# Moving the shared experts of three token tiles behind the routed experts in a fused attention and mixture-of-experts kernel

## Chip, cores and metric

The kernel runs on one core of a Trainium2 chip. The metric is the device time of one execution in microseconds (us). It is written in a language in which each engine has its own instruction queue, in the order of the program text, and engines wait for each other through counting semaphores.

## The reference

64 images of 3 x 64 x 64 are cut into 16 patches each, which gives 1024 tokens of 256 features. Everything is in float32.

```python
h = patches(x) @ W.T + b + pos_emb                 # 1024 x 256
h = h + attention(layernorm(h))                    # latent kv, 16 heads, 16 tokens per image
xt = layernorm(h)                                  # 1024 x 256
scores = softmax(xt @ gate_w.T)                    # 8 experts
idx = top_k(scores + gate_bias, 2)
for e in range(8):                                 # routed experts, 256 wide
    y += gate_e * ((silu(xt @ w1[e].T) * (xt @ w3[e].T)) @ w2[e].T)
z = (silu(xt @ sw1.T) * (xt @ sw3.T)) @ sw2.T      # shared experts, 512 wide
out = h + y + z
```

The shared experts need no routing: every token goes through them.

## The kernel before

**Tiles.** The 1024 tokens are 8 tiles of 128 (g = 0 to 7). The attention part is a software pipeline over the tiles. The routed experts work on 24 slot tiles of 128 rows (j = 0 to 23), gathered by expert, in six blocks of four (u = 0 to 3); the first and the last block are written out, the others are a loop.

**Shared experts of a tile g.** Six steps: `shared_up` twice (TensorE, PE, two products of 128 x 512, in banks `pj[g % 2]`; both together are `shared_up2`), `shared` on ScalarE (tanh, L475), `shared` on VectorE (two gate steps, L698 and L700, which release `sh_ok`), `shared_t` (PE, four transposes into bank 4 or 6), `shared_T` (ScalarE copies to `hsT`, releases `hsT_ok`), `shared_down` (PE, product of 128 x 256 into bank 5), and `shared_add` (VectorE adds it to `acc[:, g]`, L704, and releases `acc_ok`). Tiles 0 and 1 and the up products of 2 are worked into the last slots of attention. In a float32 product each matmul of the program stands as two in the trace.

**Routing.** Behind attention VectorE works out the top two experts and the place of each token (L724 to L805). It ends with four lane masks (L788); PE makes the routing table from them with 16 products (L1100), behind a wait on `lanes`. Then VectorE writes the row numbers (L795, L796), and GpSimd (POOL) issues one indirect gather for each slot tile (L372), four ahead. PE waits for a gather in `gathered`, transposes it into bank 0 or 1, and ScalarE and VectorE split it into a high part and a low part (`xgT`, L402 and L819).

**Expert weights** are split in the same manner into a high part (ScalarE, `high_part`, L490) and a low part (GpSimd for w1 and w3, L366; VectorE for w2, four steps, L813, `w_low2`). The first expert product waits for all of them and for `et_ok` (L805).

**What stands between routing and the experts.** The order on PE is: count products, `shared_t(2)`, `shared_up2(4)`, `shared_down(2)`, `shared_t(3)`, `shared_up2(5)`, the table, `shared_down(3)`, `shared_t(4)`, then `shared_up2(g)`, `shared_down(g - 2)`, `shared_t(g - 1)` for g = 6 and 7, `shared_down(6)`, `shared_t(7)`, the first two gathers' transposes, `shared_down(7)` and the first expert product. On VectorE a `low` part of w2 and the gate steps and the add of a tile alternate.

**A slot tile** is: `up` (six split matmuls of 128 x 512 against `we13`, L1146, recorded at L862), tanh (ScalarE, L523), two gate steps (VectorE, L824, L827), `hidden` (PE, two transposes), copy and low part of `ehT`, `down` (six matmuls against `we2`), `result` (ScalarE copies to `kc` or `ks`, `y_ok`), and a scatter to `y_rows` in HBM (GpSimd, L378). On PE `down` of slot tile j - 1 follows `hidden` of j.

**The end.** SyncE waits for the last scatters, loads `y_rows` back in four loads of two token tiles each (L312, into `blk`). For each load r VectorE adds the two expert rows (L852) and adds them to `acc` (L855); then the two tiles are written out, one from SyncE's and one from ScalarE's queue.

The helpers `product` (L862), `transposed` (L868) and `copy` (L402) record their instructions under their own lines.

Of the kernel before, what the change touches and what calls it, by code (L numbers as in the profile page):

```python
# [60 lines left out]
EPS = 1e-5  # L61
RING = 4
BLOCKS = SLOT_TILES // RING


C_ID = 0
# [67 lines left out]
def build(nc, xp, w_emb, w_qd, w_kv, w_o, w_gs, w_s2, w_e13, w_e2, rows, consts, out):  # L134
    ctx = ExitStack()
    with ctx:
# [123 lines left out]
        def heads(ap):  # L260
            return ap.rearrange("p (h j d) -> p h j d", h=HEADS, j=2)

        def shared_banks(g):


            return pj[g][0:2] if g < 2 else (at[g % 2][0], at[0][1])

        def vx_bank(u, r):

# [125 lines left out]
        def _(act):  # L395
# [76 lines left out]
            def shared(g):  # L472

                act.wait_ge(s["sh_ps"], g + 1)
                nc.scalar.activation(th[g % 2][:], pj[g % 2][0][:], ACT.Tanh, scale=0.5).then_inc(s["sh_tanh"], 1)  # L475

            def shared_T(g):
                copy(hsT[g % 2][:], shared_banks(g)[0][:], "hsT_ps", g + 1, "hsT_ok")

            slots(act, slot)  # L480

# [11 lines left out]
                high_part()  # L493
            shared(2)
            high_part()
            for g in range(3, TILES):
                shared(g)
                shared_T(g - 1)
                for _ in range(3 if g < 5 else 1 if g < 6 else 0):
                    high_part()  # L500
            shared_T(TILES - 1)

            def experts(it, first=False, last=False):
                for u in range(RING):
                    j, b = RING * it + u, u % 2
                    if first and u == 0:
                        copy(xgT[0][:, 0, :], bank[0][:, 0:D], "xgT_ps", 1, "xgT_hi")
                        copy(xgT[1][:, 0, :], bank[1][:, 0:D], "xgT_ps", 2, "xgT_hi")
                        tanh(0, 0)
                        copy(xgT[0][:, 0, :], bank[0][:, 0:D], "xgT_ps", 3, "xgT_hi")  # L510
                    if not (last and u == RING - 1):
                        tanh(j + 1, 1 - b)
                    if not (last and u >= RING - 3):
                        copy(xgT[1 - b][:, 0, :], bank[1 - b][:, 0:D], "xgT_ps", j + 4, "xgT_hi")
                    copy(ehT[b][:, 0, :], bank[4 + b][:, 0:INTER], "ehT_ps", j + 1, "ehT_hi")
                    if not (first and u == 0):
                        result(it, u - 1)
                if last:
                    result(it, RING - 1)

            def tanh(j, b):
# [12 lines left out]
            with act.Fori(2, BLOCKS - 1) as it:  # L534
                experts(it)
            experts(BLOCKS - 1, last=True)
            for g in range(1, TILES, 2):
                act.wait_ge(s["f_ok"], g // 2 + 1)
                act.dma_start(out[g * P:(g + 1) * P, :], acc[:, g, :]).then_inc(s["out_b"], 16)

        @block.vector
        def _(dve):
# [150 lines left out]
                    shared_add(1)  # L693

            def shared(g):
                u = g % 2
                dve.wait_ge(s["sh_tanh"], g + 1)
                nc.vector.scalar_tensor_tensor(hs[u][:], th[u][:], 1.0, pj[u][0][:], ALU.add, ALU.mult).then_inc(s["sh_gate"], 1)  # L698
                dve.wait_ge(s["sh_gate"], g + 1)
                nc.vector.scalar_tensor_tensor(hs[u][:], hs[u][:], 0.5, pj[u][1][:], ALU.mult, ALU.mult).then_inc(s["sh_ok"], 1)  # L700
# [102 lines left out]
            step(nc.vector.tensor_tensor(tlv, bc(end, SLOT_TILES, 1), bc(cst[:, C_TILE:C_TILE + SLOT_TILES], E, 2), ALU.is_le))  # L803
            step(nc.vector.tensor_reduce(tf[:], tlv, AX.X, ALU.add))
            nc.vector.tensor_scalar(ti[:], tf[:], float(E - 1), None, ALU.min).then_inc(s["et_ok"], 1)  # L805
            lows = iter(list(enumerate(weight_blocks()))[E:])
            for g in range(4, TILES):
                if g > 4:
                    shared(g)

                n, (w, high, low) = next(lows)
                dve.wait_ge(s["w_high"], n + 1)
                nc.vector.tensor_tensor(low, w, high.bitcast(F32), ALU.subtract).then_inc(s["w_low2"], 1)  # L813
                shared_add(g - 1)

            def low(dst, src, at, done, got):

# [12 lines left out]
            def experts(it, first=False, last=False):  # L830
                for u in range(RING):
                    j, b = RING * it + u, u % 2
                    if first and u == 0:
                        low(xgT[0], bank[0][:, 0:D], 1, "xgT_ok", "xgT_hi")
                        low(xgT[1], bank[1][:, 0:D], 2, "xgT_ok", "xgT_hi")
                        shared_add(TILES - 1)
                        hidden(0, 0)
                        low(xgT[0], bank[0][:, 0:D], 3, "xgT_ok", "xgT_hi")
                    if not (last and u == RING - 1):
                        hidden(j + 1, 1 - b)  # L840
                    if not (last and u >= RING - 3):
                        low(xgT[1 - b], bank[1 - b][:, 0:D], j + 4, "xgT_ok", "xgT_hi")
                    low(ehT[b], bank[4 + b][:, 0:INTER], j + 1, "ehT_ok", "ehT_hi")

            experts(0, first=True)
            with dve.Fori(1, BLOCKS - 1) as it:
                experts(it)
            experts(BLOCKS - 1, last=True)
            for r in range(TILES // 2):
                dve.wait_ge(yg_in[r], 16)  # L850
                sum2 = yg[r][:, :, 0, :]
                nc.vector.tensor_tensor(sum2, sum2, yg[r][:, :, 1, :], ALU.add).then_inc(s["f_add"], 1)  # L852
                dve.wait_ge(s["f_add"], r + 1)
                a2 = acc[:, 2 * r:2 * r + 2, :]
                nc.vector.tensor_tensor(a2, a2, sum2, ALU.add).then_inc(s["f_ok"], 1)  # L855

        @block.tensor
        def _(pe):
# [186 lines left out]

            def shared_up(g, n):

                u = g % 2
                if n == 0:
                    pe.wait_ge(s["xn2T_kept"], g + 1)  # L1050
                    if g < 2:
                        pe.wait_ge(s["qT_ok"], TILES - 1 + g)
                        pe.wait_ge(s["kx_ok"], 2 * (TILES - 1 + g))
                    elif g < 4:
                        pe.wait_ge(s["acc_ok"], g - 1)
                    else:
                        pe.wait_ge(s["sh_ok"], g - 1)
                m = product(pj[u][n][:], [(xn2T[:, g, k * P:(k + 1) * P], wgs[:, k, E + n * SINTER:E + (n + 1) * SINTER])
                                          for k in range(KD)])
                if n == 1:  # L1060
                    m.then_inc(s["sh_ps"], 1)

            def shared_t(g):
                pe.wait_ge(s["sh_ok"], g + 1)
                if 2 <= g < 4:
                    pe.wait_ge(s["lg_ok"], TILES - 3 + g)
                elif g >= 4:
                    pe.wait_ge(s["hsT_ok"], g - 1)
                transposed(shared_banks(g)[0], hs[g % 2], KS, "hsT_ps")

            def shared_down(g):
                pe.wait_ge(s["hsT_ok"], g + 1)
                if g > 2:
                    pe.wait_ge(s["acc_ok"], g)
                product(shared_banks(g)[1][:, 0:D], [(hsT[g % 2][:, k * P:(k + 1) * P], ws2[:, k, :]) for k in range(KS)])\
                    .then_inc(s["z_ps"], 1)

            pe.wait_ge(s["ld_emb0"], 16)
# [12 lines left out]
            shared_up2(4)  # L1091
            shared_down(2)
            shared_t(3)
            shared_up2(5)

            pe.wait_ge(s["lanes"], 3)
            for ch in range(NCH):
# [2 lines left out]
                m = nc.tensor.matmul(bank[7][:, 256:256 + 4 * SLOT_TILES], lane1[ch // 4][:, ch % 4, :],  # L1100
                                     what[:, ch * 2 * SLOT_TILES:(ch + 2) * 2 * SLOT_TILES], start=ch == 0, stop=ch == NCH - 1)
            m.then_inc(s["tab_ps"], 1)
            shared_down(3)
            shared_t(4)
            for g in range(6, TILES):
                shared_up2(g)
                shared_down(g - 2)
                shared_t(g - 1)
            shared_down(TILES - 2)
            shared_t(TILES - 1)  # L1110

            def gathered(t, u):

# [43 lines left out]
            def experts(t, first=False, last=False):  # L1157


                if first:  # L1160

                    gathered(0, 0)
                    gathered(0, 1)
                    shared_down(TILES - 1)
                    pe.wait_ge(s["w_low"], E)
                    pe.wait_ge(s["w_low2"], len(weight_blocks()) - E)
                    pe.wait_ge(s["et_ok"], 1)
# [4 lines left out]
                for u in range(RING):  # L1172
                    if u == 0:
                        w_up = up_weights(of[1])
                    if not (last and u == RING - 1):
                        up(t, u + 1, w_up)
                    if not (first and u == 0):
                        w_down = down_weights(of[u - 1])
                    if not (last and u >= RING - 3):
                        gathered(t, u + 3)  # L1180
                    if u < RING - 2 or (u == RING - 2 and not last):
                        w_up = up_weights(of[u + 2])
                    hidden(t, u)
                    if not (first and u == 0):
                        down(t, u - 1, w_down)
                if last:
                    down(t, RING - 1, down_weights(of[RING - 1]))

            experts(0, first=True)
            with pe.Fori(RING, SLOT_TILES - RING, RING) as t:  # L1190
# [76 lines left out]
```

## Time and profile before

| | us |
|---|---|
| median of 3 runs | 288.83 (287.76 to 293.73) |
| the profiled execution's own time | 287.76 |
| its span | 287.8 |
| PE busy | 229.6 (80%) |
| VectorE (DVE) busy | 183.3 (64%) |
| ScalarE (ACT) busy | 118.7 (41%) |
| GpSimd (POOL) busy | 94.1 (33%) |

The span is the time from the first to the last event of one profiled execution. An engine's busy time says how much it worked, not whether the end waited for it; for that the chain of waits is read.

### The profile page before, as it was taken

To read this page: it belongs to the slowest core of one execution; us is meant where nothing else is said; L and a number is where in the kernel's file an instruction comes from. 1 tells how busy PE (TensorE), PEld (TensorE's weight loads), DVE (VectorE), ACT (ScalarE), POOL (GpSimd) and SP (SyncE) were. 2 spreads that over 40 slices of the span, in tenths; PEclk is the share of its full clock that TensorE was granted. 3 is DMA by queue.
4 is the path that set the end of the run, shared out by engine and by line. 5 is a ranking of instruction groups with operands and counts; after the bars stand their busy time and mean duration, and the time that the engine had idled before them with its cause. 6 is when DMAs were issued, how large, how long until landed. Compare 5 with 4: busy or idle time off the path is not lost.

```text
span 287.8 us, 4702 instructions
## 1 busy us (share of the span) xinstructions
PE 229.6 (80%) x1596; PEld 174.3 (61%) x1597; DVE 183.3 (64%) x415; ACT 118.7 (41%) x286; POOL 94.1 (33%) x122
## 2 busy tenths in 40 slices
PE   2596899999999979989870659998989789798600
PEld 2364677878677747566530335767878678687500
DVE  0236697887969792955389999755646464464324
ACT  1005748375655754552270325222335353444300
POOL 0022121312122121000069380421376675753500
PEclk9869999999999995999995597999999999999965
DMA  7408500505041230213000000010222222421267
GB/s 271 165 6 297 175 1 2 186 0 184 23 159 43 84 113 19 55 75 128 18 0 0 2 0 0 22 53 3 72 91 79 88 91 80 103 73 38 71 202 253
DMA packets 10399, 23.92 MB, mean 83 GB/s; under 512 B 1616, under 2 KB 3664, under 8 KB 10256
## 3 DMA queue, kind: packets, MB, share of 16 engines
q1 hardware_dynamic: 7072, 15.74, 16.0%
q0 software_dynamic: 2304, 6.29, 7.3%
q10 hardware_dynamic: 1008, 1.69, 1.7%
q8 instruction: 9, 0.15, 0.2%
q14 instruction: 6, 0.05, 0.1%
HBM read 18.48 MB, written 5.24 MB: 82 GB/s over the span
## 4 chain that ended last, share of the span: by engine, by line
PE 57%; DVE 24%; ACT 6%; issue 5%; DMA 5%; POOL 1%; DVEq 0%; SPq 0%; POOLq 0%; ACTq 0%
PE bank L862 33%; PE bank L881 9%; PE bank L868 6%; PE bank L935 4%; PE bank L947 4%; DMA blk<-y_rows 2%; ACT blk L402 2%; ACT blk L410 2%; DMA wemb<-w_emb 2%; DVE blk L593 1%; DVE xn L561 1%; PE bank L1100 1%; DVE st L551 1%; DVE sc L607 1%; DVE sc L737 1%
## 5 line engine op out<-in xcount | busy, mean ns | idle before, releaser
L331 POOL TENSOR_TENSOR st<-st,cst 128x1 f32<-128x1 f32 x24 | 13.2, 549 | 89.6 <-DVE st L556 89.2
L862 PE MATMUL bank<-we13h,xgT 128*128 x96 | 30.9, 403 | 6.7 <-DVE xgT L819 6.7
L862 PE MATMUL bank<-wgs,xn2T 128*128 128x512 f32 x64 | 31.5, 634 | 0.0
L881 PE MATMUL bank<-wemb,xt 128*128 128x256 f32 x96 | 25.7, 423 | 6.1 <-DMA wemb<-w_emb 5.4
L402 ACT COPY blk<-bank 128x512 f32<-128x512 f32 x32 | 18.6, 586 | 27.1 <-PE bank L935 26.4
L824 DVE SCALAR_TENSOR_TENSOR kr<-qr,bank 128x256 f32<-128x256 f32 x24 | 10.1, 421 | 28.1 <-ACT qr L523 28.1
L410 ACT ACTIVATE blk<-bank,cst 128x256 f32<-128x256 f32 x64 | 25.9, 476 | 2.2 <-PE bank L862 1.5
L881 PEld LDWEIGHTS bank<-wemb,xt 128*128 128x128 f32 x96 | 20.1, 215 | 9.9 <-DMA wemb<-w_emb 5.0
L366 POOL TENSOR_TENSOR we13l<-we,we13h 128x1024 fp32r<-128x1024 f32 x8 | 20.3, 2572 | 9.8 <-ACT we13h L490 9.8
L523 ACT ACTIVATE qr<-bank 128x256 f32<-128x256 f32 x24 | 9.2, 383 | 33.3 <-PE bank L862 33.3
L862 PEld LDWEIGHTS bank<-we13h,xgT 128*128 128x128 f32 x96 | 16.5, 188 | 9.9 <-issue 7.7
L935 PE MATMUL bank<-cst,blk 128*128 128x128 f32 x128 | 21.0, 295 | 1.9 <-DVE lg L635 1.3
L862 PE MATMUL bank<-we2h,ehT 128*128 x96 | 21.2, 302 | 0.0
L372 POOL DMA_INDIRECT qc<-xn_rows,tb x12 | 12.6, 1049 | 25.1 <-DVE tb L796 11.3
L862 PEld LDWEIGHTS bank<-wgs,xn2T 128*128 128x128 f32 x64 | 12.8, 210 | 12.1 <-issue 12.0
L593 DVE TENSOR_TENSOR blk<-bank,cst 128x1024 f32<-128x1024 f32 x16 | 19.4, 1212 | 0.0
L935 PEld LDWEIGHTS bank<-cst,blk 128*128 128x128 f32 x128 | 15.0, 148 | 5.9 <-ACT blk L402 2.0
L378 POOL DMA_INDIRECT y_rows<-ks,tb x12 | 11.8, 984 | 14.4 <-ACT ks L402 14.1
L402 ACT COPY hsT<-bank 128x512 f32<-128x512 f32 x8 | 4.7, 586 | 28.6 <-PE bank L868 28.5
L598 DVE TENSOR_TENSOR sc<-bank,cst 128x512 f32<-128x512 f32 x8 | 5.5, 692 | 17.2 <-PE bank L947 17.2
L862 PE MATMUL bank<-ws,hsT 128*128 128x256 f32 x64 | 15.4, 383 | 0.9 <-ACT hsT L402 0.9
L862 PE MATMUL bank<-we13l,xgT 128*128 x48 | 15.0, 393 | 0.0
(147 smaller groups left out, 510.2 us busy)
## 6 DMA issues: line engine op xcount, KB each, us to landing
we<-w_e SPq DMA_DIRECT2D x8, 512.0 KB, 3.9
xt<-xp SPq DMA_DIRECT2D x7, 384.0 KB, 3.1
we<-w_e SPq DMA_DIRECT2D x8, 256.0 KB, 4.1
blk<-y_rows SPq DMA_DIRECT2D x4, 512.0 KB, 5.5
wgs<-w_gs SPq DMA_DIRECT2D x1, 1032.0 KB, 6.5
xn_rows<-xn SPq DMA_DIRECT2D x8, 128.0 KB, 1.7
ws<-w_s SPq DMA_DIRECT2D x1, 512.0 KB, 8.1
out<-acc SPq DMA_DIRECT2D x4, 128.0 KB, 2.7
```

The costliest lines, as they stand in the source:

```text
L331: nc.gpsimd.tensor_tensor(st[u][:, src + 1:src + 2], st[u][:, src:src + 1], cst[:, C_MHALF:C_MHALF + 1], ALU.pow).then_inc(s[tag + "_rstd" ...
L366: nc.gpsimd.tensor_tensor(low, w, high.bitcast(F32), ALU.subtract).then_inc(s["w_low"], 1)
L372: nc.gpsimd.indirect_dma_start(out=xg[j % RING], out_offset=None, in_=xn_rows, in_offset=bass.IndirectOffsetOnAxis(ap=tb[:, 1, j:j + 1], a ...
L378: nc.gpsimd.indirect_dma_start(out=y_rows, out_offset=bass.IndirectOffsetOnAxis(ap=tb[:, 2, j:j + 1], axis=0), in_=ye[j % RING], in_offset ...
L402: nc.scalar.copy(dst, src).then_inc(s[done], 1)
L410: m = nc.scalar.activation(vxT[u][:, :, hd, :], pj[u][0][:, 0:D].rearrange("p (a k) -> p a k", k=T), ACT.Copy, scale=cst[:, C_HEAD + hd:C_ ...
L593: nc.vector.tensor_tensor(kx[u][:, hf * IPT:(hf + 1) * IPT], bc(kT, HPH, 2), of, ALU.mult).then_inc(s["kx_ok"], 1)
L862: m = nc.tensor.matmul(dst, a, b, start=n == 0, stop=n == len(pairs) - 1)
L868: m = nc.tensor.transpose(dst[:, b * P:(b + 1) * P], src[:, b * P:(b + 1) * P], ident)
L881: m = nc.tensor.matmul(pj[u][0][:, 0:D], xt[u][:, k, :], wemb[:, k, :], start=k == 0, stop=k == KF - 1)
L935: m = nc.tensor.transpose(vx_bank(u, r)[:, q * P:(q + 1) * P], vxT[u][:, 4 * r + q].rearrange("p h k -> p (h k)"), ident)
L947: m = nc.tensor.matmul(b[n * QG:(n + 1) * QG, c:c + P], queries(hf, im), blocks(hf * IPT + im), start=True, stop=True, tile_position=(0, n ...
```

## The change

`LATE = 5`: token tiles 5, 6 and 7 go through the shared experts at the end. Their steps are taken out of the stretch between routing and experts, on all three engines, and put into the last block of experts and behind it. `half_of` gives the three late tiles their buffers and banks. `shared_down(3)` and `shared_t(4)`, which stood behind the table, now stand ahead of it. VectorE makes the four low parts of w2 in a row. The core of the diff:

```diff
@@ ScalarE
-            for g in range(3, TILES):
+            for g in range(3, LATE):
                 shared(g)
                 shared_T(g - 1)
-                for _ in range(3 if g < 5 else 1 if g < 6 else 0):
+                for _ in range(4 if g == 3 else 3):
                     high_part()
-            shared_T(TILES - 1)
+            shared_T(LATE - 1)
...
+                    if last and u == RING - 1:
+                        shared(LATE)
                     copy(ehT[b][:, 0, :], bank[4 + b][:, 0:INTER], "ehT_ps", j + 1, "ehT_hi")
                     if not (first and u == 0):
                         result(it, u - 1)
                 if last:
+                    shared(LATE + 1)
                     result(it, RING - 1)
...
             experts(BLOCKS - 1, last=True)
+            shared_T(LATE)
+            shared(LATE + 2)
+            shared_T(LATE + 1)
+            shared_T(LATE + 2)
@@ VectorE
-            lows = iter(list(enumerate(weight_blocks()))[E:])
-            for g in range(4, TILES):
-                if g > 4:
-                    shared(g)
-
-                n, (w, high, low) = next(lows)
+            for n, (w, high, low) in list(enumerate(weight_blocks()))[E:]:
                 dve.wait_ge(s["w_high"], n + 1)
                 nc.vector.tensor_tensor(low, w, high.bitcast(F32), ALU.subtract).then_inc(s["w_low2"], 1)
-                shared_add(g - 1)
+                if n == E:
+                    shared_add(3)
...
-                        shared_add(TILES - 1)
+                        shared_add(LATE - 1)
...
             experts(BLOCKS - 1, last=True)
+            shared(LATE)
+            shared(LATE + 1)
+            shared(LATE + 2)
+            for g in range(LATE, TILES):
+                shared_add(g)
             for r in range(TILES // 2):
@@ TensorE, shared_up and shared_t
+                    if g == LATE + 2:
+                        pe.wait_ge(s["sh_ok"], LATE + 1)
+                    elif g >= LATE:
+                        pass
...
+                elif g == LATE + 1:
+                    pe.wait_ge(s["y_ok"], SLOT_TILES - 1)
@@ TensorE, order
             shared_down(2)
             shared_t(3)
-            shared_up2(5)
+            shared_down(3)
+            shared_t(4)

             pe.wait_ge(s["lanes"], 3)
...
             m.then_inc(s["tab_ps"], 1)
-            shared_down(3)
-            shared_t(4)
-            for g in range(6, TILES):
-                shared_up2(g)
-                shared_down(g - 2)
-                shared_t(g - 1)
-            shared_down(TILES - 2)
-            shared_t(TILES - 1)
...
-                    shared_down(TILES - 1)
+                    shared_down(LATE - 1)
...
                         w_up = up_weights(of[u + 2])
+                    if last and u == RING - 1:
+                        shared_up2(LATE)
                     hidden(t, u)
                     if not (first and u == 0):
                         down(t, u - 1, w_down)
                 if last:
+                    shared_up2(LATE + 1)
                     down(t, RING - 1, down_weights(of[RING - 1]))
+                    shared_t(LATE)
+                    shared_up2(LATE + 2)
+                    shared_down(LATE)
+                    shared_t(LATE + 1)
+                    shared_down(LATE + 1)
+                    shared_t(LATE + 2)
+                    shared_down(LATE + 2)
```

## Rows read from the trace of the kernel before

**Rows 1.** The page, span in 40 slices: PE busy, in tenths.

```profile
PE   2596899999999979989870659998989789798600
```

**Rows 2.** Chain of waits, 170 to 215: start us, us, what.

```profile
174.47 4.34 PE bank L862 x8
178.81 3.54 PE bank L1100 x32
182.36 1.76 PE bank L862 x8
184.11 0.44 PE bank L868 x4
184.55 5.16 PE bank L862 x16
```

**Rows 3.** Timeline, 159 to 216: start us, us, engine, line, operation.

```profile
160.61 1.11 PE L862 MATMUL bank<-rt,cst 128*128 128x64 f32 x4 [11.04 <-DVE rt L747]
...
173.36 1.11 PE L868 MATMUL bank<-cst,hs 128*128 128x128 f32 x4 [3.59 <-DVE hs L700]
...
179.31 0.42 DVE L704 TENSOR_TENSOR acc<-bank,acc 128x256 f32<-128x256 f32 x1
...
183.09 1.19 POOL L372 DMA_INDIRECT qc<-xn_rows,tb  x1 [11.31 <-DVE tb L796]
...
184.28 1.22 DVE L813 TENSOR_TENSOR we2l<-we,we2h 128x1024 fp32r<-128x1024 f32 x1
...
184.58 1.75 POOL L372 DMA_INDIRECT qc<-xn_rows,tb  x1 [0.30 <-issue]
...
199.78 0.76 DVE L819 TENSOR_TENSOR xgT<-bank,xgT 128x256 fp32r<-128x256 f32 x2 [0.91 <-ACT xgT L402]
...
201.17 0.81 PE L862 MATMUL bank<-we13h,xgT 128*128 x2
```

**Rows 4.** Busy time in stretches: stretch, length, engines, PEclk, DMA share, GB/s.

```profile
187.00:187.50 0.50, 0.50 (x3) 0.26 (x2) 0.50 (x2) 0.00 (x0) 0.50 (x1) 1.00 0.88 205
187.50:188.00 0.50, 0.50 (x3) 0.26 (x2) 0.50 (x1) 0.00 (x0) 0.20 (x2) 1.00 0.16 57
```

**Rows 5.** The same view: stretches in which the granted clock changes.

```profile
107.00:108.00 1.00, 0.04 (x1) 0.04 (x1) 1.00 (x4) 0.24 (x1) 0.00 (x0) 0.95 0.97 383
...
114.00:115.00 1.00, 1.00 (x5) 0.67 (x5) 0.43 (x1) 0.70 (x2) 0.00 (x0) 0.64 0.00 0
...
165.00:166.00 1.00, 1.00 (x2) 0.35 (x2) 0.97 (x2) 1.00 (x2) 1.00 (x1) 0.54 0.00 0
...
176.00:177.00 1.00, 1.00 (x4) 0.52 (x3) 1.00 (x4) 1.00 (x3) 0.00 (x0) 0.92 0.00 0
```

**Rows 6.** Timeline, 255 to 290: the last block and the end.

```profile
268.20 0.40 PE L862 MATMUL bank<-we2h,ehT 128*128 x2
...
269.12 0.44 PE L868 MATMUL bank<-cst,kr 128*128 128x128 f32 x2 [0.52 <-DVE kr L827]
...
271.15 0.40 PE L862 MATMUL bank<-we2h,ehT 128*128 x2
...
271.64 0.37 ACT L402 COPY ks<-bank 128x256 f32<-128x256 f32 x1 [0.65 <-PE bank L862]
272.54 0.97 POOL L378 DMA_INDIRECT y_rows<-ks,tb  x1 [0.31 <-issue]
...
278.73 0.69 DVE L852 TENSOR_TENSOR blk<-blk 128x512 f32<-128x512 f32 x1 [8.30 <-DMA blk<-y_rows]
...
282.53 0.69 DVE L852 TENSOR_TENSOR blk<-blk 128x512 f32<-128x512 f32 x1 [1.05 <-DMA blk<-y_rows]
...
284.58 0.69 DVE L855 TENSOR_TENSOR acc<-acc,blk 128x512 f32<-128x512 f32 x1
```

**Rows 7.** Groups of instructions by shape, 184 to 198: busy us, mean ns.

```profile
L700 DVE SCALAR_TENSOR_TENSOR hs<-hs,bank 128x512 f32<-128x512 f32 x3 | 2.1, 687 | 0.1
...
L402 ACT COPY hsT<-bank 128x512 f32<-128x512 f32 x3 | 1.8, 586 | 8.3 <-PE bank L868 8.3
...
L475 ACT ACTIVATE th<-bank 128x512 f32<-128x512 f32 x2 | 1.2, 597 | 4.8 <-PE bank L862 4.8
```

More of the change, by code:

```diff
@@ L63 @@
 BLOCKS = SLOT_TILES // RING
+LATE = 5
 C_ID = 0
@@ L261, in heads, with half_of @@
             return ap.rearrange("p (h j d) -> p h j d", h=HEADS, j=2)
+        def half_of(g):
+            return g % 2 if g < LATE else (g - LATE) % 2
         def shared_banks(g):
-            return pj[g][0:2] if g < 2 else (at[g % 2][0], at[0][1])
+            return pj[g][0:2] if g < 2 else (at[half_of(g)][0], at[0][1])
         def vx_bank(u, r):
@@ L474, in shared @@
                 act.wait_ge(s["sh_ps"], g + 1)
-                nc.scalar.activation(th[g % 2][:], pj[g % 2][0][:], ACT.Tanh, scale=0.5).then_inc(s["sh_tanh"], 1)
+                nc.scalar.activation(th[half_of(g)][:], pj[half_of(g)][0][:], ACT.Tanh, scale=0.5).then_inc(s["sh_tanh"], 1)
             def shared_T(g):
-                copy(hsT[g % 2][:], shared_banks(g)[0][:], "hsT_ps", g + 1, "hsT_ok")
+                copy(hsT[half_of(g)][:], shared_banks(g)[0][:], "hsT_ps", g + 1, "hsT_ok")
             slots(act, slot)
@@ L695, in shared @@
             def shared(g):
-                u = g % 2
+                u = half_of(g)
                 dve.wait_ge(s["sh_tanh"], g + 1)
@@ L1046, in shared_up @@
             def shared_up(g, n):
-                u = g % 2
+                u = half_of(g)
                 if n == 0:
                     pe.wait_ge(s["xn2T_kept"], g + 1)
-                    if g < 2:
+                    if g == LATE + 2:
+                        pe.wait_ge(s["sh_ok"], LATE + 1)
+                    elif g >= LATE:
+                        pass
+                    elif g < 2:
                         pe.wait_ge(s["qT_ok"], TILES - 1 + g)
@@ L1066, in shared_t @@
                     pe.wait_ge(s["lg_ok"], TILES - 3 + g)
+                elif g == LATE + 1:
+                    pe.wait_ge(s["y_ok"], SLOT_TILES - 1)
                 elif g >= 4:
                     pe.wait_ge(s["hsT_ok"], g - 1)
-                transposed(shared_banks(g)[0], hs[g % 2], KS, "hsT_ps")
+                transposed(shared_banks(g)[0], hs[half_of(g)], KS, "hsT_ps")
             def shared_down(g):
@@ L1074, in shared_down @@
                     pe.wait_ge(s["acc_ok"], g)
-                product(shared_banks(g)[1][:, 0:D], [(hsT[g % 2][:, k * P:(k + 1) * P], ws2[:, k, :]) for k in range(KS)])\
+                product(shared_banks(g)[1][:, 0:D], [(hsT[half_of(g)][:, k * P:(k + 1) * P], ws2[:, k, :]) for k in range(KS)])\
                     .then_inc(s["z_ps"], 1)
```

## Prediction

> **What bounds the kernel now.** I read the page first: TensorE (PE) is busy in nearly every slice except two holes, one around 144 to 166 us (routing, on VectorE) and one at the end [rows 1]. Then the chain of waits: between the routing table and the first routed expert it is PE alone, without a gap, doing the shared experts [rows 2]. Each shared token tile there costs PE 3.44 us for the two up products, 1.72 us for the down product (5.16 us the pair) and 0.44 us for the transposes, 5.6 us in all. Meanwhile the gathers for the first experts have long landed: the second one moves its bytes at 187.0 to 188.0 us [rows 4], but the first expert product starts at 201.17 us [rows 3]. So some 13 us of PE work stand in front of an expert phase that is ready. At the end PE is idle from 271.5 us, while the last result is scattered, read back and summed [rows 6]. That is the picture in favour of the change; what remains is to follow each queue through both places.
>
> **Part 1, the middle: what moves out.** PE loses `shared_up2(5)` ahead of the table (4.34 us at 174.47, beside VectorE's work on the table, so worth nothing as busy time) and, behind the table, two `shared_up2`, three `shared_down` and three `shared_t`: 2 x 3.44 + 3 x 1.72 + 3 x 0.44 = 13.4 us that stood on the path.
>
> **But the diff also puts `shared_down(3)` and `shared_t(4)` ahead of the wait on `lanes`.** In the kernel before, the table products start at 178.81 and end at 182.35 [rows 2]. Now `shared_down(3)` stands before them on PE's queue, and it waits for `acc_ok` 3, which is `shared_add(2)`: VectorE does that only behind the four lane masks, at 179.31 to 179.73 [rows 3]. Everything that waits for the table is queued behind it: the token index, all gathers, `et_ok`. At full clock: 179.75 + 1.72 + 0.44 + 3.54 = 185.5, so the table is 3.1 us late.
>
> **The clock.** With `shared_up2(5)` gone PE is idle from 174.47 to 179.7. The rows show what such stops do: after 11 us without work PE resumed at 160.61 and the granted clock left 0.50 (1.2 GHz) in the slice 165 to 166, some 4.9 us later; after a stop of 3.59 us it resumed at 173.36 and was back at 1.00 (2.4 GHz) in 176 to 177, 2.8 us later; once, behind a stop of PE in 107 to 108, the clock was low from about 107.9 to 114.7, 6.8 us, with PE at work [rows 3, 5]. A stretch at 1.2 GHz costs half its length. For the table I take 3.9 us low, 1.9 us of loss (bounds 0 and 3.4): the table ends at 187.4, which is 5.0 us late (3.1 to 6.5). The Trainium skill, page "Perfetto Trace Analysis", section "Matmul Optimizations", speaks against this edit as well: it wants matmuls back to back in batches because the engine scales its power with use. Taken as saying that each new gap is paid for, it gives the sum at low clock; ignoring it gives the 185.5 above.
>
> **From the table to the first expert.** Gather 0 was issued at 183.09, gather 1 at 184.58, its bytes were in by 188.0 [rows 3, 4]. All 5.0 us later: gather 1 in SBUF at 193.0. PE's queue there: transposes of gathers 0 and 1 (0.22 us each), then `shared_down(4)`, 193.2 to 194.9 at full clock. VectorE: the four `low` parts of we2 now run back to back, the first at 184.28 + 5.0 = 189.3, four of 1.22 us and one `shared_add` of 0.42: done 194.6, and then the low half of xgT (the pair took 0.76 us at 199.78), first one ready at 195.0. ScalarE and GpSimd are not late: the last of twelve high parts now comes before the table. So the first expert product could start at 195.0. But PE has stood still once more, from 187.4 to the gathers, and I charge 3.9 us at low clock again, 2.0 us of loss: as if the start were 197.0 instead of 201.17. **Saving 4.2 us.** Bounds: no fall of the clock at either place gives table 185.5, gather 191.1, `shared_down(4)` done 193.1, saving 8.1; 6.8 us at low clock at both gives table 188.9, gather 194.5, start in effect 199.8, saving 1.4. I take the middle because two of the three recoveries lie at 2.8 and 4.9.
>
> The loop of experts itself is untouched: same 24 slot tiles, same waits, and its gathers get more lead, not less. Cost nothing.
>
> **Part 2, the tail: what moves in.** Times are those of the kernel before, before subtracting the saving. In the last block PE finishes `down` of slot 21 at about 268.4 [rows 6] and then, by the new order:
> - `shared_up2(5)` 3.44: 271.9. Before, PE stood 0.52 us here and went on at 269.12. Its banks are free.
> - `hidden(23)` 0.22 and `down(22)` 0.7: 272.8.
> - `shared_up2(6)` 3.44: 276.2, and only then `down(23)` 0.7 plus 0.2 to drain: 277.1. ScalarE copies it out (0.37) at 277.6 instead of 272.0 [rows 6]. So **the last routed result, the last scatter and the loads of y are 5.6 us later**: usable at 284.3 (first) and 288.1 (last) where VectorE started on them at 278.73 and 282.53. The moved up products are not in the shadow of the scatter; they delay it.
> - PE on: `shared_t(5)` 277.4, `shared_up2(7)` 280.8, `shared_down(5)` 282.5, `shared_t(6)` 283.0; the copy of hsT on ScalarE (0.59 [rows 7], with two handovers 0.8): 283.75; `shared_down(6)` 285.5, `shared_t(7)` 285.9, copy again 286.7, `shared_down(7)` 288.5, `shared_add(7)` 0.42: 289.0. Tanh (0.60) and the two gate steps of VectorE (0.69 each) for these tiles end before PE asks for them: for tile 7, tanh 281.65, gates 283.05, needed at 285.5.
> - VectorE's queue puts all three `shared_add` ahead of all four final sums. Before, two pairs of sums took 282.53 to 285.27, 2.74 us, and the first two pairs were done earlier, in the wait for the loads. Now all four stand behind 289.0: 289.0 + 5.5 = 294.5. The loads (288.1 at the latest) end before they are needed. The last output's way out is the same 2.5 us behind the last sum.
>
> So the tail ends at 294.5 instead of 285.27: **9.2 us longer**, of which PE's 16.8 us of moved work less the 13.7 us that it had been idle to 285.27 is only 3.1; the rest is the 5.5 us of sums in series and small handovers. I allow 8.5 to 10: PE has hardly a gap here, so I charge no low clock.
>
> **Sum.** 9.2 - 4.2 = +5.0 us on the profiled execution's 287.8 (its own time is its span, 287.76): 292.8. The median of the three runs is 288.83, 1.0 above it, so 293.8, slower by 1.7%. That is inside the 2% that a measurement of this kernel can tell from no change.
>
> **Rivals.**
> 1. *The clock stays low longer in the middle, or falls in more places* (6.8 us, as near 108, at each of the two stops, or on into the first experts). Saving 1.4, tail 9.2 to 10: +7.8 to +8.6, 297, slower by over 2%. The threshold of 2% (+5.8) is passed already when the saving is under 3.4, that is with 0.8 us more loss than I charge, so this case holds much: 0.38. For it: after 11 us of rest it took 4.9 us; against: the second stop's 2.8.
> 2. *The clock hardly falls.* Saving 6 to 8.1, +1 to +3: about 290.8, no difference that counts. For it: none of the stops in the middle is longer than 5.5 us; against: 3.59 us were enough for a fall. 0.20.
> 3. *The tail takes the work for nothing (faster).* The Trainium skill, page "DMA: Bandwidth & Descriptors", section "Rules for kernel authors", says to issue a transfer early, compute, and wait on it late. As a mechanism of this kernel: PE is idle from 271.5 and VectorE for 8.30 us and 1.05 us more [rows 6], beside scatter and loads. If the tail cost nothing and the middle saved up to 8.1, the time would be 280.7 to 284.6, faster by 1.4 to 2.8%. It decides from the point where the tail costs less than the middle saves: `shared_add(7)` would have to be done by 283 instead of 289. Against it is PE's sum: 16.8 us of moved products and 1.6 of routed ones do not fit between 268.4 and 283. Some of it would be real only if the sums of tiles 0 to 3 did not stand behind the adds; they do. 0.05, of which 0.03 over 2%.
> 4. *The forecast itself*, 291.5 to 294.6: 0.37.
>
> **Chances and range.** Faster by over 2%: 0.03; within: 0.59 (my case, rival 2 and the rest of rival 3); slower by over 2%: 0.38. For 8 in 10 the range takes in the middle saving between 7.5 and 1.6 and the tail's bounds: 290 to 297.5.
>
> **What the profile after should show.** Table products from about 182 (not 178.8), ending 186.9 to 187.9, with PEclk 0.5 before them; no PE work between `shared_t(3)` and `shared_down(3)`; first gather near 188; first `we13h` product at 195 to 197; four `low` parts without a gap. In the last block 3.4 us between `down` of slot 21 and the transposes of kr, twice; last `ks` copy 1 to 2 us later than before in absolute time (+5.6 - 4.2); no idle VectorE time before the final sums that a DMA ends, but one that PE ends; four sums back to back, 5.5 us. The prediction is wrong if the table ends before 185.5, if the clock in the tail falls to half (each us costs a half), or if the loads of y, not `shared_add(7)`, release the sums.

## The result and the profile after

| | kernel before | changed kernel |
|---|---|---|
| median, us | 289.15 (287.76 to 293.73, 4 runs) | 295.22 (294.08 to 296.10, 4 runs) |
| ratio to before | | 1.0199, 95% interval 1.0136 to 1.0262 |
| span of the profiled execution | 287.8 | 293.5 |
| own time of the profiled execution | see below | 295.37 |

The change makes the kernel slower, by 2.0%; the interval leaves open whether it is over or under 2%. I had forecast 293.8 and +1.7%. Some executions are a few us slower throughout, at a lower granted clock; ratios leave these out, so they lie a little beside the quotients of the medians. Every execution of the changed kernel has a time 1.8 to 1.9 us above its span (295.37 against 293.5), and so has every execution of the kernel before beside the experiments (289.63 against 287.8). So the 287.76 that stands ahead of the prediction as the own time of an execution with a span of 287.8 must be another execution's. What is compared from here on is span with span, 5.7 us apart, where I had summed +5.0.

I cut each trace at two events that every version has: the start of the count products (`rt,cst`, 160.61 before, 159.95 after) and the start of the last expert up product (the last record pair of `we13h`, 267.05 before, 263.35 after). "Middle" is what lies between them, "tail" goes on to the end of the last sum on VectorE. The three of these events that [rows 3] does not show, one before and two after:

```profile
267.05 0.62 PE L862 MATMUL bank<-we13h,xgT 128*128 x2
...
159.95 1.12 PE L875 MATMUL bank<-rt,cst 128*128 128x64 f32 x4 [11.03 <-DVE rt L759]
...
263.35 0.62 PE L875 MATMUL bank<-we13h,xgT 128*128 x2
```

| us | up to the count products | middle | tail | last output's way out | span |
|---|---|---|---|---|---|
| before | 160.6 | 106.4 | 18.2 | 2.5 | 287.8 |
| changed | 160.0 | 103.4 | 27.6 | 2.5 | 293.5 |
| difference | -0.7 | -3.0 | +9.4 | 0 | +5.7 |
| forecast | 0 | -4.2 | +9.2 | 0 | +5.0 |

**The middle.** The chain of waits of the changed kernel, in order of time (start, length, what), against [rows 2]:

```profile
178.72 0.35 DVE acc L716
179.07 0.14 issue
179.21 3.75 PE bank L875 x8
182.96 0.85 PE bank L881 x4
183.81 3.83 PE bank L1120 x32
...
189.86 3.60 DMA qc<-xn_rows,tb
193.47 0.04 issue
193.51 0.69 PE bank L881 x2
194.19 5.00 PE bank L875 x14
```

The add of tile 2 on VectorE releases `shared_down(3)` (3.75 us where [rows 2] have 1.76), then come the transposes of tile 4 (0.85 for 0.44) and only then the table: it starts at 183.81, not at 178.81. Between the table and the first expert product, where the chain of the kernel before stays on PE, it now runs over VectorE, GpSimd and a gather. The timeline of the same stretch, with the idle time ahead of each and what ended it:

```profile
172.70 0.66 PE L881 MATMUL bank<-cst,hs 128*128 128x128 f32 x4 [2.63 <-DVE hs L712]
...
179.21 3.75 PE L875 MATMUL bank<-ws,hsT 128*128 128x256 f32 x8 [5.85 <-DVE acc L716]
...
188.37 1.19 POOL L377 DMA_INDIRECT qc<-xn_rows,tb  x1 [17.25 <-DVE tb L808]
...
191.35 0.69 PE L881 MATMUL bank<-cst,qc 128*128 128x128 f32 x2 [3.71 <-DMA qc<-xn_rows,tb]
...
193.99 3.62 PE L875 MATMUL bank<-ws,hsT 128*128 128x256 f32 x8
...
197.05 1.22 PE L875 MATMUL bank<-we13h,xgT 128*128 x2
```

PE waits 5.85 us for an add, 3.71 us for a gather, then does `shared_down(4)` at half speed, and the first expert product starts at 197.05, 4.1 us before the 201.17 of [rows 3], 3.5 us if the 0.66 us by which everything ahead was earlier is taken off. Of these 3.5 us 0.4 are lost again in the first expert product, which takes 1.22 us instead of 0.81; with that the middle's saving is 3.0. The granted clock (the figure behind those of the five engines), against [rows 5]:

```profile
173.00:174.00 1.00, 0.36 (x4) 0.12 (x2) 0.90 (x4) 0.61 (x2) 0.00 (x0) 1.00 0.00 0
174.00:175.00 1.00, 0.00 (x0) 0.00 (x0) 0.86 (x5) 1.00 (x2) 0.00 (x0) 0.51 0.00 0
...
184.00:185.00 1.00, 1.00 (x9) 1.00 (x9) 0.00 (x0) 0.43 (x1) 0.00 (x0) 0.87 0.00 0
...
191.00:192.00 1.00, 0.65 (x2) 0.29 (x2) 1.00 (x2) 0.00 (x0) 0.69 (x2) 0.54 0.00 0
...
197.00:198.00 1.00, 1.00 (x4) 0.81 (x3) 0.35 (x1) 0.00 (x0) 0.85 (x1) 0.54 0.45 135
```

The clock is at its low level (1.2 GHz) from 174.0 to within the slice 184 to 185, and again from 191 to within 197 to 198. In the kernel before it was low once here, until 176 to 177, under `shared_t(3)` and the first part of `shared_up2(5)`; the table and everything behind it ran at 1.00.

**The tail.** Timeline, against [rows 6]:

```profile
269.09 3.59 PE L875 MATMUL bank<-wgs,xn2T 128*128 128x512 f32 x8
...
273.49 0.37 ACT L407 COPY ks<-bank 128x256 f32<-128x256 f32 x1 [0.17 <-PE bank L875]
...
274.14 0.97 POOL L383 DMA_INDIRECT y_rows<-ks,tb  x1 [3.17 <-ACT ks L407]
...
283.21 1.99 PE L875 MATMUL bank<-ws,hsT 128*128 128x256 f32 x8 [0.67 <-ACT hsT L407]
...
285.24 0.42 DVE L716 TENSOR_TENSOR acc<-bank,acc 128x256 f32<-128x256 f32 x1 [2.68 <-PE bank L875]
285.59 0.68 DVE L865 TENSOR_TENSOR blk<-blk 128x512 f32<-128x512 f32 x1
...
290.29 0.69 DVE L868 TENSOR_TENSOR acc<-acc,blk 128x512 f32<-128x512 f32 x1
```

The up products of tile 6 stand ahead of the last routed result. PE's last product ends at 285.2, VectorE has waited for it (2.68 us, ended by PE), and the four final sums follow in one piece, 5.4 us, none of them with a wait for a load in front. In [rows 6] two DMA waits (8.30 and 1.05 us) ended VectorE's idle time there.

### The profile page after: what moved, and what is told of

It reads as the page before. It is cut to its first block, busy times and chain, and to the rows that moved or that the text cites. A ratio compares the mean times of both kernels' runs of the same rounds, so it can differ in the third digit from the quotient of the medians.

```text
span 293.5 us, 4700 instructions
## 1 busy us (share of the span) xinstructions
PE 233.4 (79%) x1596; PEld 176.3 (60%) x1597; DVE 183.3 (62%) x415; ACT 118.7 (40%) x286; POOL 95.1 (32%) x122
## 4 chain that ended last, share of the span: by engine, by line
PE 58%; DVE 27%; ACT 6%; issue 5%; DMA 3%; POOL 1%; DVEq 0%; POOLq 0%; ACTq 0%
PE bank L875 34%; PE bank L894 8%; PE bank L881 6%; PE bank L960 4%; PE bank L948 4%; ACT blk L407 2%; ACT blk L415 2%; DMA wemb<-w_emb 2%; PE bank L1120 1%; DVE blk L605 1%; DMA qc<-xn_rows,tb 1%; DVE xn L573 1%; DVE st L563 1%; DVE sc L619 1%; DVE sc L749 1%
## 5 line engine op out<-in xcount | busy, mean ns | idle before, releaser
L894 PE MATMUL bank<-wemb,xt 128*128 128x256 f32 x96 | 25.0, 415 | 6.0 <-DMA wemb<-w_emb 5.3
L875 PE MATMUL bank<-ws,hsT 128*128 128x256 f32 x64 | 18.9, 448 | 7.2 <-DVE acc L716 5.9
L371 POOL TENSOR_TENSOR we13l<-we,we13h 128x1024 fp32r<-128x1024 f32 x8 | 20.3, 2572 | 9.8 <-ACT we13h L495 9.8
L875 PEld LDWEIGHTS bank<-we13h,xgT 128*128 128x128 f32 x96 | 16.8, 191 | 10.0 <-issue 7.7
L948 PE MATMUL bank<-cst,blk 128*128 128x128 f32 x128 | 20.3, 288 | 1.8 <-DVE lg L647 1.2
L875 PEld LDWEIGHTS bank<-ws,hsT 128*128 128x128 f32 x64 | 14.0, 226 | 10.9 <-issue 7.0
L605 DVE TENSOR_TENSOR blk<-bank,cst 128x1024 f32<-128x1024 f32 x16 | 19.4, 1213 | 0.0
L383 POOL DMA_INDIRECT y_rows<-ks,tb x12 | 11.8, 983 | 19.7 <-ACT ks L407 19.4
```

The source lines that it names most:

```text
L371: nc.gpsimd.tensor_tensor(low, w, high.bitcast(F32), ALU.subtract).then_inc(s["w_low"], 1)
L383: nc.gpsimd.indirect_dma_start(out=y_rows, out_offset=bass.IndirectOffsetOnAxis(ap=tb[:, 2, j:j + 1], axis=0), in_=ye[j % RING], in_offset ...
L605: nc.vector.tensor_tensor(kx[u][:, hf * IPT:(hf + 1) * IPT], bc(kT, HPH, 2), of, ALU.mult).then_inc(s["kx_ok"], 1)
L875: m = nc.tensor.matmul(dst, a, b, start=n == 0, stop=n == len(pairs) - 1)
L894: m = nc.tensor.matmul(pj[u][0][:, 0:D], xt[u][:, k, :], wemb[:, k, :], start=k == 0, stop=k == KF - 1)
L948: m = nc.tensor.transpose(vx_bank(u, r)[:, q * P:(q + 1) * P], vxT[u][:, 4 * r + q].rearrange("p h k -> p (h k)"), ident)
```

## Experiments

All start from the changed kernel unless said otherwise. The kernel before was run beside each set (medians 290.24 beside experiments 1 to 3 and the first of 4, 289.88 beside the second of 4, 5, 6 and 7, 289.93 beside 8); ratios are to it, and are compared with the changed kernel's 1.0199. That ratio is itself known to 0.6 points only, so a difference of two ratios is known to 0.7 to 0.9 points, some 2 us or more (an estimate from the intervals). The lengths read from a profile are finer, but each is that of one execution.

| kernel | median, us | ratio, 95% interval | middle | tail | span |
|---|---|---|---|---|---|
| before | 289.15 | 1 | 106.4 | 18.2 | 287.8 |
| changed | 295.22 | 1.0199 (1.0136 to 1.0262) | 103.4 | 27.6 | 293.5 |
| late work left out | 286.95 | 0.9863 (0.9793 to 0.9933) | 101.8 | 18.5 | 286.3 |
| table first | 291.49 | 1.0051 (1.0017 to 1.0084) | 97.9 | 27.6 | 288.7 |
| sums between | 291.08 | 1.0004 (0.9969 to 1.0040) | 102.0 | 24.0 | 289.9 |
| unused products, first time | 294.49 | 1.0147 (1.0072 to 1.0223) | 99.2 | 27.6 | 290.1 |
| the same, again | 292.15 | 1.0093 (1.0059 to 1.0127) | 99.3 | 27.6 | 290.1 |
| y first | 295.93 (1 run) | | 103.3 | 28.5 | 294.1 |
| table first, sums between | 287.39 | 0.9917 (0.9883 to 0.9951) | 98.6 | 24.2 | 285.5 |
| two tiles late | 282.40 | 0.9730 (0.9677 to 0.9783) | 96.5 | 20.3 | 279.9 |
| the same, add earlier | 281.92 | 0.9723 (0.9690 to 0.9755) | 96.5 | 19.4 | 279.1 |

**1. The late work left out.** Does the tail cost what I summed?

```diff
-                    if last and u == RING - 1:
-                        shared_up2(LATE)
...
-                    shared_up2(LATE + 1)
                     down(t, RING - 1, down_weights(of[RING - 1]))
-                    shared_t(LATE)
-                    shared_up2(LATE + 2)
-                    shared_down(LATE)
...
```

and the late `shared`, `shared_T` and `shared_add` with it.

> The changed kernel without any late work: the shared experts of tiles 5, 6 and 7 are left out on all three engines, so the output lacks them. This measures the tail by itself. My steps: the tail costs 9.2 us, so this kernel is 9.2 us (8.5 to 10) under the changed one, near 286 against 295.2, and still 3 us under the kernel before, which is all that the middle saves. Rival (the tail hides part of the work, and the middle is what lost the time): it is less than 5 us under the changed kernel, and at or above the kernel before.

The output lacks the shared experts of tiles 5, 6 and 7. The tail is 18.5 us, so the late work costs 9.1 us there, as summed (9.2); VectorE again waits for the loads:

```profile
276.80 0.69 DVE L853 TENSOR_TENSOR blk<-blk 128x512 f32<-128x512 f32 x1 [8.22 <-DMA blk<-y_rows]
```

By ratio it lies 3.4% (9.7 us) under the changed kernel, by the medians 8.3 us, on either side of the 9.2. It is 1.4% (interval 0.7 to 2.1) under the kernel before: that is all that taking 13.4 us of PE work out of the middle brought. The rival is out.

**2. The table first.** What does the new order ahead of the table cost?

```diff
             shared_t(3)
-            shared_down(3)
-            shared_t(4)
...
             m.then_inc(s["tab_ps"], 1)
+            shared_down(3)
+            shared_t(4)
```

> The changed kernel with the down product of tile 3 and the transposes of tile 4 put back behind the table products. My steps (order and clock): the table starts near 177 to 178 instead of 183.8, at the low clock, and ends near 183.5, some 4 us earlier; gather 1 lands near 189.4; the low parts of we2 end at 190.7; the first expert product comes 5 to 6 us earlier. Total 5.5 us (4 to 6.5) under the changed kernel, near 289.7. Rival (it is the clock alone that makes the table late, the order is nothing, because PE is slow in either order): under 1.5 us gained.

```profile
177.70 3.70 PE L1118 MATMUL bank<-wemb,on 128*128 128x96 f32 x16 [3.25 <-DVE on L800]
181.20 2.32 PE L1118 MATMUL bank<-wemb,pT 128*128 128x96 f32 x16
...
192.53 0.81 PE L875 MATMUL bank<-we13h,xgT 128*128 x2
```

The table starts at 177.70 and ends at 183.5. It runs at the low clock for its first half (3.70 us for what took 1.92 in other runs) and is still over 4 us earlier than with `shared_down(3)` ahead. The middle is 5.5 us shorter than the changed kernel's. The ratio falls by 1.5%, 4.3 us. The rival (clock alone) is out: the order counts even where the clock is low. The run also corrects a term of the prediction: without `shared_up2(5)` the table starts at 177.70, 0.95 us before the 178.65 of the kernel before (their count products start within 0.03 us of each other). So that product did stand on the path there, by about 1 us, and was not worth nothing. The row of the kernel before:

```profile
178.65 1.92 PE L1100 MATMUL bank<-wemb,on 128*128 128x96 f32 x16
```

**3. Sums between the adds.**

```diff
-            for g in range(LATE, TILES):
-                shared_add(g)
-            for r in range(TILES // 2):
...
+            shared_add(LATE)
+            final(0)
+            shared_add(LATE + 1)
+            final(1)
+            final(2)
+            shared_add(LATE + 2)
+            final(3)
```

> The changed kernel with VectorE's queue at the end in another order: final sums of pairs 0, 1 and 2 between the late adds instead of all four behind them. My steps: three of four pairs (1.37 us each) go into waits for PE, 4.1 us gained, near 291.1. Rival (the loads of y bound the end, last one near 283 to 285): 0 to 2 us gained, and the sums wait for a DMA.

```profile
280.17 0.69 DVE L860 TENSOR_TENSOR blk<-blk 128x512 f32<-128x512 f32 x1 [0.54 <-DMA blk<-y_rows]
...
284.24 0.69 DVE L860 TENSOR_TENSOR blk<-blk 128x512 f32<-128x512 f32 x1 [0.40 <-DMA blk<-y_rows]
...
285.58 0.42 DVE L716 TENSOR_TENSOR acc<-bank,acc 128x256 f32<-128x256 f32 x1
```

The tail is 3.6 us shorter, not 4.1: the sums now do meet the loads, for 0.54 and 0.40 us, and the last add comes 0.4 us after the end of PE's last product. The ratio falls by 2.0%, 5.6 us, more than the tail explains; 3.6 us lies at the lower end of what the intervals allow. In the profile the middle is 1.4 us shorter as well, with the same instructions, but the count products start 1.35 us later, so that the span too differs by 3.6 us.

**4. Products that nobody uses.** How much of the middle is the clock?

```diff
+            def warm(n):
+                for k in range(n):
+                    nc.tensor.matmul(pj[1][0][:], xn2T[:, 7, 0:P], wgs[:, 0, E:E + SINTER], start=True, stop=True)
...
             shared_t(3)
+            warm(4)
             shared_down(3)
...
             m.then_inc(s["tab_ps"], 1)
+            warm(4)
```

> The changed kernel with four idle-time products of 128 x 512 on PE into an unused bank behind the transposes of tile 3, and four more behind the table; their results are not used. Order of all other work as in the changed kernel. If the low clock makes the middle's saving smaller than the order alone would: the clock is at 1.00 when the down product of tile 3 starts near 179.2, the table ends near 185.0 instead of 187.65, the first expert product starts near 192.7 instead of 197.05, and the total is 4.5 us (3.5 to 5) under the changed kernel, near 290.7. Rival (the clock costs little, the wait for adds, gathers and low parts sets the start): within 1 us of the changed kernel.

> The same kernel as with the eight unused products, timed in more rounds, since its four times lay between 291.9 and 296.4. If the low clock is what they save: the median is 3.5 to 4.5 us under the changed kernel (ratio to the kernel before near 1.005 to 1.008), and the profile has the first expert product near 33.3 us behind the start of the count products. Rival (they save nothing across executions): ratio near 1.015 to 1.02.

Stretches of the second one, and its timeline:

```profile
176.00:178.00 2.00, 2.00 (x6) 0.98 (x5) 2.00 (x5) 1.92 (x3) 0.00 (x0) 0.98 0.00 0
...
190.00:192.00 2.00, 0.39 (x3) 0.39 (x4) 2.00 (x3) 0.33 (x1) 1.60 (x2) 1.00 0.24 76
```

```profile
179.86 1.96 PE L875 MATMUL bank<-ws,hsT 128*128 128x256 f32 x8 [1.09 <-DVE acc L716]
...
191.88 1.89 PE L875 MATMUL bank<-ws,hsT 128*128 128x256 f32 x8
193.91 0.74 PE L875 MATMUL bank<-we13h,xgT 128*128 x2
```

Both down products that had taken 3.75 and 3.62 us take 1.96 and 1.89, the first expert product comes 33.3 us behind the count products instead of 37.1, and the middle is 4.1 us shorter, with 8.1 us more of matmuls on PE (4.5 in the first gap, 3.6 in the second). By time the gain is less certain. The first timing, of four executions, has a median only 0.7 us under the changed kernel's, which is where I had put the rival, and a ratio 0.5% lower; the second, of eight, has a ratio 1.1% lower, 3.1 us, with 1 to 5 us allowed by the intervals. That is under the 3.5 that I had asked for as the least. The profiles show the mechanism, that what follows the unused products runs at the high clock; the times show that it pays, but not how much to within a few us. Part of the missing share may be that the changed kernel's profiled execution had one of the longer middles: the same middle took 103.4, 101.8, 102.0 and 103.3 us in the changed kernel and in experiments 1, 3 and 5. Set against their mean of 102.6 the products save 3.3 us.

**5. The last routed result first.**

```diff
-                    shared_up2(LATE + 1)
                     down(t, RING - 1, down_weights(of[RING - 1]))
+                    shared_up2(LATE + 1)
```

> The changed kernel with the down product of the last slot tile ahead of the up products of tile 6 (and ScalarE's copy of it ahead of the tanh). The last scatter and the loads of y come 3.4 us earlier. My steps: the end hangs on the last late add, not on the loads, so from the last expert up product to the last sum it stays at 27.6 us, within 0.5. Rival (the delayed scatter is what makes the tail long): 3.4 us shorter, 24.2 us.

```profile
269.57 0.50 PE L875 MATMUL bank<-we2h,ehT 128*128 x2 [0.57 <-DVE ehT L827]
...
271.28 0.97 POOL L383 DMA_INDIRECT y_rows<-ks,tb  x1 [0.57 <-ACT ks L407]
...
285.82 0.42 DVE L716 TENSOR_TENSOR acc<-bank,acc 128x256 f32<-128x256 f32 x1 [2.68 <-PE bank L875]
```

The last scatter comes 8.2 us behind the last up product instead of 10.8, 2.6 us earlier and not 3.4, and the tail is 28.5 us, 0.8 us longer, where I had allowed 0.5. PE now stands still for 0.57 us where the up products of tile 6 had covered the wait for VectorE. The rival is out: with three tiles late and all final sums behind the adds, PE's chain of late products sets the end and the loads don't.

**6. Both single edits.**

> The changed kernel, three tiles late, with both single edits: the table first, and the sums between the adds. If the two losses are independent: 97.9 us from the count products to the last expert up product and 24.0 us from there to the last sum, 9 us under the changed kernel, near 286.3, and 3 us under the kernel before. Rival (they overlap): 6 us or less under the changed kernel.

Middle 98.6, tail 24.2, span 8.0 us under the changed kernel's and ratio 2.8% (8.2 us) lower, where the two edits had given 5.5 and 3.6: nearly independent, a little short of the 9 expected. The kernel passes below the kernel before, by 0.8%.

**7. Two tiles late, not three.** LATE = 6, and:

```diff
@@ TensorE
             shared_t(3)
             shared_up2(5)
...
             m.then_inc(s["tab_ps"], 1)
             shared_down(3)
             shared_t(4)
-            for g in range(6, TILES):
-                shared_up2(g)
-                shared_down(g - 2)
-                shared_t(g - 1)
-            shared_down(TILES - 2)
-            shared_t(TILES - 1)
+            shared_t(5)
+            shared_down(4)
...
                     down(t, RING - 1, down_weights(of[RING - 1]))
+                    shared_up2(LATE)
+                    shared_up2(LATE + 1)
+                    shared_t(LATE)
+                    shared_down(LATE)
+                    shared_t(LATE + 1)
+                    shared_down(LATE + 1)
@@ VectorE
             shared(4)
+            shared(5)
...
+            shared(LATE)
+            shared(LATE + 1)
+            final(0)
+            final(1)
+            shared_add(LATE)
+            final(2)
+            shared_add(LATE + 1)
+            final(3)
```

This diff is against the kernel before; the new names, the banks' waits, ScalarE's order and the places of the adds between the low parts are left out.

> Only tiles 6 and 7 late (11.2 us of PE work, less than the 13.7 us in which PE was idle at the end); the up products of tile 5 stay ahead of the table, the table is first as before, tile 5 is finished beside the gathers; the last slot tile's down product is ahead of the late work; the final sums stand between the late adds. My steps: first expert product 10 to 11 us earlier than in the kernel before (29.5 to 31 us behind the start of the count products, instead of 40.6), tail 0 to 1.5 us longer than before (18.2 to 19.7), so 9 to 10.5 us under the kernel before, near 280. Rival (PE's total work and not its place sets the time; VectorE's queue of low parts and gates is as late): 3 us or less under before.

```profile
176.00:178.00 2.00, 2.00 (x6) 0.87 (x5) 2.00 (x6) 1.80 (x2) 0.00 (x0) 1.00 0.00 0
...
190.00:192.00 2.00, 0.98 (x4) 0.88 (x5) 0.79 (x3) 0.00 (x0) 1.68 (x2) 1.00 0.43 125
```

```profile
178.50 1.92 PE L1120 MATMUL bank<-wemb,on 128*128 128x96 f32 x16
...
191.02 0.72 PE L878 MATMUL bank<-we13h,xgT 128*128 x2 [1.38 <-DVE xgT L826]
...
273.58 1.97 PE L878 MATMUL bank<-ws,hsT 128*128 128x256 f32 x8 [1.62 <-DVE acc L713]
```

The first expert product comes 10.0 us earlier than before, 30.6 us behind the count products, and PE now waits for VectorE there (1.38 us). The middle has 5.6 us more PE work than in experiment 6 and is 2.1 us shorter. From 176 us on the granted clock stays at 1.00; in experiment 6's profile it was low until within 182 to 183 and again from within 189 to within 192 to 193. The tail is 2.1 us longer than before, more than the 1.5 that I had allowed: the down product of tile 7 stood 1.62 us behind an add that VectorE had put behind the sum of pair 1. By span it is 7.9 us under the kernel before, by ratio 2.7%, less than the 9 to 10.5 us of the expectation. This version differs from the changed kernel in five things (two tiles instead of three, the table first, `shared_up2(5)` ahead of it, the last routed product first, the sums between the adds); the run shows what they bring together, not each.

**8. The add of tile 6 earlier.**

```diff
             final(0)
-            final(1)
             shared_add(LATE)
+            final(1)
```

> The kernel with two late tiles, and on VectorE the add of tile 6 ahead of the final sum of pair 1 instead of behind it. In the run with two late tiles the down product of tile 7 waited 1.62 us for that add. My reading: it now waits for ScalarE's copy alone, 0.8 us; the tail goes from 20.3 to 19.4 us (0.8 to 1.0 us less), the total near 281.5. Rival (the loads of y bound that end): no change.

```profile
272.70 1.99 PE L878 MATMUL bank<-ws,hsT 128*128 128x256 f32 x8 [0.68 <-ACT hsT L407]
```

The wait is 0.68 us, for ScalarE's copy, the tail is 19.4 us as expected, and the span 0.8 us shorter. By time (medians 282.40 and 281.92, ratios 0.9730 and 0.9723) the two can't be told apart. At 0.9723 it is the best version tried, 2.8% under the kernel before.

## Why the prediction was right where it was, and where it missed

- **The tail, +9.2 us: right, +9.4.** ScalarE's copy of the last routed result came 5.6 us later behind the last up product, as summed, and the scatter 5.3 us (10.8 against 5.5). Experiment 5 shows this harmless by itself; experiment 3 shows what the four sums in one piece cost (3.6 us); experiment 1 shows both together with PE's own sum (9.1 us). The steps' times met the trace to within 0.4 us when they are counted from the last up product, and the clock stayed at 1.00 there.
- **The table behind `shared_down(3)` and its wait: right.** It is released by the add, as read from the program's text. Putting the table first gives 5.5 us of the middle back (experiment 2), more than any other single edit.
- **The term that was mis-sized is the clock's loss ahead of the table.** I took 3.9 us at 1.2 GHz behind each resumption of PE. The trace has about 5.0 behind the first (179.21 to within 184 to 185) and 4.4 behind the second (193.51 to within 197 to 198). `shared_down(3)`, `shared_t(4)` and the table took 8.4 us, where they take 5.7 at full clock: 2.7 us lost, where I charged 1.9. Behind the second stop some 2.0 us were lost, as charged. The table ended at 187.65, on the scale of the kernel before 188.3, where I had 187.4.
- **What this did to the sum.** The middle saved 3.0 us in the profiled execution, not 4.2, and the tail cost 0.2 more; against that stand 0.7 us of luck ahead of the count products. Together they are the distance between +5.0 and +5.7.
- **How much of the miss is the one execution.** In the three other profiles of the same middle (experiments 1, 3 and 5) the saving is 3.1 to 4.6 us against the one profile of the kernel before, and the low clock lasted 2.9 to 4.9 us behind the first resumption and 3.4 to 4.4 behind the second. The mean saving of all four is 3.8. So 4.2 and 3.9 lie inside what executions of it do. Experiment 4 has 4.1 us from a high clock at both places in one profile, and some 3 us by ratio, against the 3.9 that I charged.
- **The rows behind the 3.9.** I read the first recovery as 4.9 us. The row 165 to 166 has a mean of 0.54, so the clock rose near its end, 5.3 us behind 160.61. And low clock for 3.9 us from 179.75 puts the start of the table at 183.8, not "from about 182" as I listed; it started at 183.81.
- **`shared_t(3)` was to run at the low clock as before.** In this execution it ran at full clock (0.66 us for 1.11) and the clock fell just behind it, at 174.0. So it was in experiment 5, and these are the two long middles (103.4 and 103.3 us); in experiments 1 and 3 the clock fell before `shared_t(3)`, and their middles are 101.8 and 102.0. That the one leads to the other isn't shown.
- **The first expert product at 195 to 197:** 197.05, or 197.7 on the scale of the kernel before. VectorE had its low parts and both low halves of xgT by 195.2; PE's transposes and `shared_down(4)` at half speed, behind the second gather, came last.
- **`shared_up2(5)` "worth nothing":** about 1 us on the path of the kernel before (experiment 2). It changed nothing here, since `shared_down(3)` took its place ahead of the table.
- **Rivals.** Rival 1 (clock low for longer, over 2%) and the forecast can't be told apart by the time: the ratio is 1.0199 with an interval on both sides of 2%. The middle's 3.0 us is under the 3.4 that I had named as the threshold, and far from the 1.4 of that rival in full. Rival 2 (the clock hardly falls) is out: the clock was at 0.50 for 10 us and again for 7. Rival 3 (the tail takes the work for nothing) is out for three tiles. Its mechanism comes nearer with two: with 11.2 us of PE work behind the last routed product and the sums between the adds, the tail pays 2.1 us in experiment 7 and 1.2 us in experiment 8. That is the advice of the Trainium skill, page "DMA: Bandwidth & Descriptors", section "Rules for kernel authors", to issue a transfer early, compute and wait late; these two runs agree with it, and the changed kernel shows what it costs when the work is longer than the wait.

What stays open: of the 1.5% that experiment 2 gives back, how much is the wait for the add and how much the low clock in which the table then runs, since moving one moves the other. And in the best version the first expert product waits 1.38 us for the low half of xgT, which VectorE makes behind the low parts of w2; low parts on another engine weren't tried.

## What to carry to other kernels

Work that is moved into idle time has to be followed on every queue that it leaves and joins: here the same 16.8 us of products brought 1.4% where they left, and cost 3.4% where they arrived, because their adds stood ahead of the final sums and they were more than the hole could hold. Where they left, part of the gain was lost again to a wait and a low clock ahead of the routing table. Before moving, compare the moved engine time with the length of the hole: 16.8 us did not fit into 13.7; 11.2 did, and still cost 1.2 us. And keep the producer of what others wait for (here the routing table) ahead of anything that waits for another engine.

## What the runs showed of the hardware

- Matmuls that nobody uses made the kernel faster: 8.1 us of them brought 3.1 us by the ratios (1 to 5 by their intervals), because what followed ran at 2.4 instead of 1.2 GHz. In experiments 7 and 8 real products stood in that place, and the granted clock stayed at 1.00 from 176 us on.
- The same instructions between the same two events took 101.8 to 103.4 us in four profiles. The place at which the clock changes moves between executions: behind PE's first resumption it rose after 2.9, 3.2, 4.9 and 5.0 us. Behind the same stop of 11.0 us ahead of the count products it rose after 5.3 us in the kernel before and 7.2 us in the changed kernel.
- An indirect gather's issue on GpSimd took 0.94 to 0.97 us in most cases and 1.75 to 1.97 us for some of those that ran beside VectorE's low parts of 128 x 1024; in experiment 7 one of those took 0.96, so the cause isn't shown. In the changed kernel the chain of waits runs over such an issue, that of the second gather (1.75 us at 189.86).
